# A depthwise and pointwise convolution layer on eight cores: another order of the calls in one strip

## The chip, the cores and the metric

The kernel runs on all eight cores of one Trainium2 chip. Each core computes 4 of the 32 images and talks to no other core. The time of a run is that of its slowest core, in microseconds (us). A core has five engines that run side by side, each through its own list of instructions in a fixed order, and that wait for each other by semaphores: TensorE (PE, matrix products), VectorE (DVE), ScalarE (ACT), GpSimd (POOL) and SyncE (SP, which here issues loads and stores). PEld is TensorE's loading of weights. Transfers (DMA) are issued by SP and POOL and carried out by 16 DMA engines that the queues of the core share.

## What is computed

For each image x (256 channels of 64 x 64 points, float32):

```python
edge = relu(bn(dwconv3x3(x, edge_w)))                  # one 3x3 filter per channel
att = sigmoid(relu(mean(x) @ fc1_w.T) @ fc2_w.T)       # one factor per image and channel
out = bn1(einsum(concat([x * att, edge]), fusion_w) + fusion_b)   # 512 -> 256 channels
out = dwconv3x3(out, deform_w)                         # again one 3x3 filter per channel
out = bn2(einsum(out, balance_w) + balance_b)          # 256 -> 256 channels
result = out * x
```

## The kernel before

An image is cut into 4 strips of 16 rows, so a core has 16 strips, numbered k = 0 to 15. The 256 channels are two chunks, c = 0 and c = 1, of 128 partitions each. x stays in a ring of 8 strips (`xring`) that also takes the result. Each strip passes through five stages, and the work on one strip lies over about four steps of the program:

- `conv1(k, c, n, n+1)` on VectorE: tap n of the first 3x3 filter, added in PSUM (`acc1`, one accumulator per chunk). The first taps of chunk 0 are matrix products with a diagonal on TensorE (`conv`); chunk 1 is begun by ScalarE (`begin_acc1`). The tap to the right is computed by ScalarE (`side1_out`) and added by GpSimd (`add_side1`). Then ScalarE applies bn and relu (`edge_out`). From strip 1 on, VectorE has 6 taps in chunk 0 and 7 in chunk 1; the other calls in its list find no tap and do nothing. The last tap writes `edge`.
- `w1(k, u)` on TensorE: the product that mixes x and edge, in four quarters u (output chunk u // 2, half u % 2), into two PSUM halves `prod`. ScalarE copies each out with bn (`mix_out(k, u)`) into `mix`.
- The second 3x3 filter on `mix`: ScalarE begins the one shared accumulator `acc2` with the centre tap (`begin_acc2`), VectorE adds three taps (`conv2`; the third writes `y`), and five side taps are ScalarE's (`side_out(k, n, c)`, n = 0 to 4), each into a tile of `terms`.
- The five side terms are added up outside VectorE. `sum_a` (L801) is a DMA that adds two tiles onto two others, 1 MB in all. `sum_c` (L811) is a DMA that adds one of these onto the other, 512 KB; it waits for `sum_a` to land. The fifth term is written into a tile that `sum_a` has read, so `side_out(k, 4, c)` waits for it too. `sum_d` (L821) is a GpSimd addition of the fifth, after `sum_c`. `finish_y` (L831) is a GpSimd addition of the sum to `y`. Strip 14 has four side terms in each chunk and strip 15 has two; VectorE takes the rest.
- `w2(k, u)` on TensorE (L388): the last product, into the same `prod`; `times_x(k, u)` on VectorE (L704) adds the bias and multiplies by x; SP stores the strip.

At the first strip of an image TensorE and ScalarE also compute the attention (`squeeze`, `hide`, `excite`, `attend`), from sums of x that ScalarE takes (`sum_middle`, `sum_end`, two per strip).

Each engine has a function `step(k)` that lists its calls for one step, written out by hand, and runs it for k = 0 to 17. In step k VectorE works at conv1 of strip k + 1, conv2 of strip k - 1 and times_x of strip k - 2; TensorE at w1(k), w2(k - 2) and the diagonals for strip k + 2. An engine can't pass by a call that waits. TensorE's list in a step is w1(k, 0 to 3), w2(k - 2, 0), then a product for conv, w2(k - 2, 1), w2(k - 2, 2), a product, w2(k - 2, 3) and two products. `w2(k - 2, 0)` needs y of both chunks; `w2(k - 2, 2)` and `w2(k - 2, 3)` wait until times_x 0 and 1 have emptied `prod`.

Below, "strip k - 1's a-sum of chunk 0" is what `sum_a(k - 1, 0)` starts.

## Time and profile before

| | |
|---|---|
| median of three runs | 485.41 us (484.6 to 485.92) |
| the profiled execution | 486.22 us |
| its span on the slowest core (core 5) | 484.3 us; the eight cores lie between 477.6 and 484.3 |
| VectorE busy | 421.5 us, 87% of the span |
| TensorE busy | 423.3 us, 87%, at a mean granted clock of 0.96 on this core |
| ScalarE busy | 363.0 us, 75% |
| GpSimd busy | 271.6 us, 56% |
| DMA engines | POOL's transfers 54.8% of the 16 engines' span, SP's 20.6% |

The span runs from the first to the last instruction of the core; the time of the run is 1.9 us longer. Busy shares are means over the whole span. The chain of waits is the work that ended last, followed back from the end: at each step to what released it. For VectorE a step runs from its first conv1 instruction to the next step's, and two of these starts give its length.

### The profile page before, as it was taken

To read this page: it belongs to the slowest core of one execution; us is meant where nothing else is said; L and a number is where in the kernel's file an instruction comes from. 1 tells how busy PE (TensorE), PEld (TensorE's weight loads), DVE (VectorE), ACT (ScalarE), POOL (GpSimd) and SP (SyncE) were. 2 spreads that over 40 slices of the span, in tenths; PEclk is the share of its full clock that TensorE was granted. 3 is DMA by queue.
4 is the path that set the end of the run, shared out by engine and by line. 5 is a ranking of instruction groups with operands and counts; after the bars stand their busy time and mean duration, and the time that the engine had idled before them with its cause. 6 is when DMAs were issued, how large, how long until landed. Compare 5 with 4: busy or idle time off the path is not lost.

```text
span 484.3 us, 3641 instructions; the slowest of 8 cores (477.6 to 484.3 us)
## 1 busy us (share of the span) xinstructions
PE 423.3 (87%) x1004; PEld 182.0 (38%) x1004; DVE 421.5 (87%) x397; ACT 363.0 (75%) x404; POOL 271.6 (56%) x165
## 2 busy tenths in 40 slices
PE   3959897899899979997998989899899999897456
PEld 1424342343443434443443434344343434343122
DVE  2489899999899989999699999989899999965872
ACT  1075799997988978898787979889888888884300
POOL 1000327775849575756648575776659495863710
PEclk9989998999999989999899999999999999999577
DMA  7980068788898979798887979896858888787823
GB/s 176 267 321 1 1 113 146 131 181 220 179 225 171 214 170 230 168 206 204 172 215 131 232 166 224 180 214 120 200 104 173 175 173 174 144 202 147 190 70 116
DMA packets 23044, 82.88 MB, mean 171 GB/s; under 512 B 2400, under 2 KB 2416, under 8 KB 23024
## 3 DMA queue, kind: packets, MB, share of 16 engines
q0 software_dynamic: 12768, 48.24, 54.8%
q1 hardware_dynamic: 10256, 34.41, 20.6%
q8 instruction: 8, 0.13, 0.1%
q14 instruction: 12, 0.10, 0.1%
HBM read 17.63 MB, written 16.78 MB: 71 GB/s over the span
## 4 chain that ended last, share of the span: by engine, by line
DMA 26%; DVE 24%; issue 18%; ACT 11%; PE 11%; POOL 8%; SPq 1%; POOLq 1%; ACTq 0%; DVEq 0%
DMA terms<-terms 23%; DVE ps_acc L663 15%; PE ps_prod L388 7%; ACT terms L510 7%; POOL y L831 4%; DVE ps_acc L688 4%; ACT edge L458 3%; PE ps_acc L277 3%; DMA xring<-in_x 3%; DVE xring L704 2%; DVE y L688 2%; POOL edge L791 2%; POOL terms L801 1%; DVE edge L663 1%; SPq L216 1%
## 5 line engine op out<-in xcount | busy, mean ns | idle before, releaser
L663 DVE SCALAR_TENSOR_TENSOR ps_acc<-xring,prm,ps_acc 128x1008 f32<-128x1008 f32 (+3 forms) x173 | 207.3, 1252 | 5.6 <-ACT ps_acc L447 3.4
L510 ACT ACTIVATE terms<-mix,prm 128x1024 f32<-128x1024 f32 x152 | 165.8, 1138 | 10.1 <-DMA terms<-terms 10.1
L388 PE MATMUL ps_prod<-y,w_all 128*128 128x512 f32 x256 | 129.8, 636 | 36.6 <-POOL y L831 32.7
L344 PE MATMUL ps_prod<-edge,w1e 128*128 128x512 f32 x256 | 122.0, 598 | 5.3 <-ACT edge L458 5.3
L330 PE MATMUL ps_prod<-xring,w1x_att 128*128 128x512 f32 x256 | 121.1, 597 | 0.3 <-ACT mix L482 0.3
L791 POOL TENSOR_TENSOR edge<-edge,term 128x1008 f32<-128x1008 f32 x30 | 74.3, 2725 | 52.0 <-DVE edge L663 52.0
L688 DVE SCALAR_TENSOR_TENSOR ps_acc<-mix,prm,ps_acc 128x1024 f32<-128x1024 f32 x72 | 92.5, 1284 | 5.2 <-ACT ps_acc L496 4.2
L388 PEld LDWEIGHTS ps_prod<-y,w_all 128*128 128x128 f32 x256 | 49.5, 202 | 109.2 <-issue 59.4
L831 POOL TENSOR_TENSOR y<-y,terms 128x1024 f32<-128x1024 f32 x32 | 83.3, 2602 | 12.2 <-DVE y L688 10.2
L821 POOL TENSOR_TENSOR terms<-terms 128x1024 f32<-128x1024 f32 x28 | 75.7, 2703 | 15.9 <-DMA terms<-terms 15.9
L277 PE MATMUL ps_acc<-xring,diag 128*128 128x504 f32 (+1 forms) x152 | 77.0, 629 | 8.2 <-DMA xring<-in_x 8.2
L704 DVE SCALAR_TENSOR_TENSOR xring<-ps_prod,bn,xring 128x512 f32<-128x512 f32 x64 | 47.9, 748 | 32.8 <-PE ps_prod L388 32.8
L344 PEld LDWEIGHTS ps_prod<-edge,w1e 128*128 128x128 f32 x256 | 48.3, 190 | 67.4 <-issue 58.8
L330 PEld LDWEIGHTS ps_prod<-xring,w1x_att 128*128 128x128 f32 x256 | 49.0, 192 | 63.0 <-issue 59.1
L801 POOL DMA_DIRECT2D terms<-terms x32 | 43.0, 1343 | 52.7 <-ACT terms L510 47.9
L482 ACT ACTIVATE mix<-ps_prod,bn 128x512 f32<-128x512 f32 x64 | 49.5, 773 | 27.4 <-PE ps_prod L344 24.0
L811 POOL DMA_DIRECT2D terms<-terms x30 | 27.1, 904 | 67.9 <-DMA terms<-terms 67.6
L458 ACT ACTIVATE edge<-edge,bn 128x1024 f32<-128x1024 f32 x32 | 39.4, 1233 | 27.0 <-DVE edge L663 23.5
L496 ACT ACTIVATE ps_acc<-mix,prm 128x1024 f32<-128x1024 f32 x32 | 35.5, 1109 | 23.0 <-DVE y L688 22.9
L277 PEld LDWEIGHTS ps_acc<-xring,diag 128*128 128x128 f32 x152 | 30.5, 204 | 44.8 <-issue 44.7
L663 DVE SCALAR_TENSOR_TENSOR edge<-xring,prm,ps_acc 128x1024 f32<-128x1024 f32 x32 | 40.9, 1278 | 0.6
L688 DVE SCALAR_TENSOR_TENSOR y<-mix,prm,ps_acc 128x1024 f32<-128x1024 f32 x32 | 40.8, 1275 | 0.2
(46 smaller groups left out, 115.1 us busy)
## 6 DMA issues: line engine op xcount, KB each, us to landing
terms<-terms POOLq DMA_DIRECT2D x30, 1024.0 KB, 8.3
xring<-in_x SPq DMA_DIRECT2D x32, 512.0 KB, 7.2
terms<-terms POOLq DMA_DIRECT2D x32, 512.0 KB, 4.6
out<-xring SPq DMA_DIRECT2D x30, 512.0 KB, 4.5
out<-xring SPq DMA_DIRECT2D x4, 256.0 KB, 2.0
w1x<-in_w_t SPq DMA_DIRECT2D x1, 256.0 KB, 15.1
w1e<-in_w_t SPq DMA_DIRECT2D x1, 256.0 KB, 14.2
w_all<-in_w_t SPq DMA_DIRECT2D x1, 256.0 KB, 15.2
```

Of the source, the lines that this page charges most:

```text
L277: mm = nc.tensor.matmul(in_rows(acc1[c][:, at:at + rows * WIDTH])[:, :, col:col + cols], diag[:, c, n, :], x_rows(k, c, half * HALF_ROWS + ...
L330: mm = nc.tensor.matmul(prod[:, u % 2, :], w1x_att[:, (k // STRIPS) % 2, cc, (u // 2) * P:(u // 2 + 1) * P], x_half(k, 2 * cc + u % 2), st ...
L344: mm = nc.tensor.matmul(prod[:, u % 2, :], w1e[:, cc, (u // 2) * P:(u // 2 + 1) * P], edge[:, k % 2, cc, half * HALF:(half + 1) * HALF], s ...
L388: mm = nc.tensor.matmul(prod[:, u % 2, :], w2_all[:, cc, o * P:(o + 1) * P], y[:, k % 2, cc, half * HALF:(half + 1) * HALF], start=(cc == ...
L458: nc.scalar.activation(strip, strip, ACT.Relu, bias=bn[:, 1, c:c + 1], scale=bn[:, 0, c:c + 1]).then_inc(edge_ready[c], 1)
L510: nc.scalar.activation(in_rows(terms[:, c, k % TERM_BUFS, TERM_HOME[n], :]), mix_rows(k, c, tap), ACT.Copy, scale=prm[:, at:at + 1]).then_ ...
L663: nc.vector.scalar_tensor_tensor(out=home, in0=x_rows(k, c, top + dy, rows, col + dx, cols), scalar=prm[:, at:at + 1], in1=acc, op0=ALU.mu ...
L688: nc.vector.scalar_tensor_tensor(out=in_rows(home), in0=mix_rows(k, c, tap), scalar=prm[:, at:at + 1], in1=in_rows(acc2[:]), op0=ALU.mult, ...
L704: nc.vector.scalar_tensor_tensor(out=x_half(k, u), in0=prod[:, u % 2, :], scalar=shift[:, 4 + o:5 + o], in1=x_half(k, u), op0=ALU.add, op1 ...
L791: nc.gpsimd.tensor_tensor(strip, strip, term1_rows(c), ALU.add).then_inc(side1_added[c], 1)
L821: nc.gpsimd.tensor_tensor(tiles[:, 0, :], tiles[:, 0, :], tiles[:, 1, :], ALU.add).then_inc(summed[c]["d"], 1)
L831: nc.gpsimd.tensor_tensor(y[:, k % 2, c, :], y[:, k % 2, c, :], terms[:, c, k % TERM_BUFS, 0, :], ALU.add).then_inc(y_ready[c], 1)
```

## The change

Only the order of the calls in `step(k)` is changed, on ScalarE, VectorE and GpSimd. No call, size or wait is added or removed. TensorE, SP and what stands ahead of the loop are as before. Calls whose strip does not exist, and calls without a tap, do nothing wherever they stand.

```diff
--- before.py
+++ after.py
@@ -538,33 +538,33 @@
                     sum_x(k, c)
 
             def step(k):
+                begin_acc1(k + 2, 0)
                 side_out(k - 1, 3, 0)
-                sum_middle(k + 3, 0)
                 begin_acc2(k - 1, 0)
                 mix_out(k, 0)
-                sum_middle(k + 3, 1)
                 side_out(k - 1, 0, 1)
-                mix_out(k, 1)
-                side1_out(k + 1, 0)
-                begin_acc1(k + 2, 0)
                 side_out(k - 1, 1, 1)
                 side_out(k - 1, 2, 1)
+                mix_out(k, 1)
+                sum_middle(k + 3, 0)
+                side_out(k - 1, 3, 1)
+                side1_out(k + 1, 0)
                 mix_out(k, 2)
+                sum_middle(k + 3, 1)
+                side1_out(k + 1, 1)
+                mix_out(k, 3)
+                sum_end(k + 4, 0)
+                begin_acc2(k - 1, 1)
+                sum_end(k + 4, 1)
                 side_out(k - 1, 4, 0)
-                side_out(k - 1, 3, 1)
-                side1_out(k + 1, 1)
-                sum_end(k + 4, 0)
-                mix_out(k, 3)
-                begin_acc2(k - 1, 1)
+                side_out(k, 0, 0)
                 begin_acc1(k + 2, 1)
-                edge_out(k + 1, 0)
-                sum_end(k + 4, 1)
-                side_out(k, 0, 0)
                 side_out(k, 1, 0)
                 hide(k + 1)
-                edge_out(k + 1, 1)
+                edge_out(k + 1, 0)
                 attend(k + 1)
                 side_out(k, 2, 0)
+                edge_out(k + 1, 1)
                 side_out(k - 1, 4, 1)
 
             edge_out(0, 0)
@@ -708,40 +708,40 @@
             def step(k):
                 conv1(k + 1, 1, 0, 1)
                 conv1(k + 1, 0, 0, 1)
+                conv1(k + 1, 1, 1, 2)
                 conv1(k + 1, 0, 1, 2)
-                conv1(k + 1, 1, 1, 2)
+                conv1(k + 1, 1, 2, 3)
                 conv1(k + 1, 0, 2, 3)
-                conv1(k + 1, 1, 2, 3)
+                conv2(k - 1, 0, 0, 1)
                 conv1(k + 1, 0, 3, 4)
                 conv1(k + 1, 1, 3, 4)
                 conv1(k + 1, 0, 4, 5)
+                conv2(k - 1, 0, 1, 2)
                 conv1(k + 1, 0, 5, 6)
                 conv1(k + 1, 1, 4, 5)
-                conv2(k - 1, 0, 0, 1)
-                conv2(k - 1, 0, 1, 2)
-                conv1(k + 1, 1, 5, 6)
                 conv2(k - 1, 0, 2, 3)
-                conv1(k + 1, 1, 6, 7)
                 conv2(k - 1, 0, 3, 4)
                 conv2(k - 1, 0, 4, 5)
+                conv2(k - 1, 0, 5, 6)
                 conv1(k + 1, 0, 6, 7)
-                conv2(k - 1, 0, 5, 6)
+                conv1(k + 1, 1, 5, 6)
                 times_x(k - 2, 0)
                 conv2(k - 1, 0, 6, 7)
-                conv2(k - 1, 0, 7, 8)
-                conv1(k + 1, 1, 7, 8)
+                conv1(k + 1, 1, 6, 7)
                 conv2(k - 1, 1, 0, 1)
                 times_x(k - 2, 1)
+                conv2(k - 1, 0, 7, 8)
+                conv1(k + 1, 0, 7, 8)
                 conv2(k - 1, 1, 1, 2)
                 times_x(k - 2, 2)
+                conv1(k + 1, 1, 7, 8)
                 conv2(k - 1, 1, 2, 3)
                 conv2(k - 1, 1, 3, 4)
                 conv2(k - 1, 1, 4, 5)
                 conv2(k - 1, 1, 5, 6)
                 conv2(k - 1, 1, 6, 7)
-                conv1(k + 1, 0, 7, 8)
+                conv2(k - 1, 1, 7, 8)
                 times_x(k - 2, 3)
-                conv2(k - 1, 1, 7, 8)
 
             diagonals()
             reduce_x(3, 0)
@@ -833,16 +833,16 @@
                                         ).then_inc(y_ready[c], 1)
 
             def step(k):
+                sum_a(k - 1, 1)
+                finish_y(k - 2, 1)
+                add_side1(k + 1, 0)
                 sum_c(k - 1, 0)
-                finish_y(k - 2, 1)
-                sum_a(k - 1, 1)
-                add_side1(k + 1, 0)
                 add_side1(k + 1, 1)
+                sum_c(k - 1, 1)
                 sum_d(k - 1, 0)
-                sum_c(k - 1, 1)
                 sum_a(k, 0)
+                finish_y(k - 1, 0)
                 sum_d(k - 1, 1)
-                finish_y(k - 1, 0)
 
             for k in range(TOTAL + 2):
                 step(k)
```

GpSimd (POOL), one step in the middle of the program, first before and then in the changed kernel. L801 is sum_a, L811 sum_c, L791 add_side1, L821 sum_d and L831 finish_y; the waits name the chunk by their last digit.

```order
L811 DMA terms<-terms 128x1024 [waits summed_a0,side_ready0]
L831 TENSOR_TENSOR y<-y,terms 128x1024 [waits summed_d1,acc2_tap1,summed_c1,summed_a1]
L801 DMA terms<-terms 128x2x1024 [waits side_ready1]
L791 TENSOR_TENSOR edge<-edge,term 128x16x63 [waits acc1_tap0,side1_ready0]
L791 TENSOR_TENSOR edge<-edge,term 128x16x63 [waits acc1_tap1,side1_ready1]
L821 TENSOR_TENSOR terms<-terms 128x1024 [waits summed_c0,side_ready0]
L811 DMA terms<-terms 128x1024 [waits summed_a1,side_ready1]
L801 DMA terms<-terms 128x2x1024 [waits side_ready0]
L821 TENSOR_TENSOR terms<-terms 128x1024 [waits summed_c1,side_ready1]
L831 TENSOR_TENSOR y<-y,terms 128x1024 [waits summed_d0,acc2_tap0,summed_c0,summed_a0]
```

```order
L801 DMA terms<-terms 128x2x1024 [waits side_ready1]
L831 TENSOR_TENSOR y<-y,terms 128x1024 [waits summed_d1,acc2_tap1,summed_c1,summed_a1]
L791 TENSOR_TENSOR edge<-edge,term 128x16x63 [waits acc1_tap0,side1_ready0]
L811 DMA terms<-terms 128x1024 [waits summed_a0,side_ready0]
L791 TENSOR_TENSOR edge<-edge,term 128x16x63 [waits acc1_tap1,side1_ready1]
L811 DMA terms<-terms 128x1024 [waits summed_a1,side_ready1]
L821 TENSOR_TENSOR terms<-terms 128x1024 [waits summed_c0,side_ready0]
L801 DMA terms<-terms 128x2x1024 [waits side_ready0]
L831 TENSOR_TENSOR y<-y,terms 128x1024 [waits summed_d0,acc2_tap0,summed_c0,summed_a0]
L821 TENSOR_TENSOR terms<-terms 128x1024 [waits summed_c1,side_ready1]
```

The a-sum of chunk 1 (L801 that waits for side_ready1) now stands ahead of finish_y of chunk 1, and finish_y no longer stands behind sum_c of chunk 0. Between the a-sum of chunk 0 and sum_c there now stand five instructions instead of two, and between that of chunk 1 and its sum_c four instead of three (the list repeats after ten rows).

ScalarE (ACT), the same step from the first mix_out (L482) to the last begin_acc2 (L496). L510 is side_out, L470 side1_out.

```order
L482 ACTIVATE mix<-ps_prod,bn 128x8x64 [waits acc2_tap0,w1_done]
L510 ACTIVATE terms<-mix,prm 128x1024 [waits y_ready1,mix_ready1]
L482 ACTIVATE mix<-ps_prod,bn 128x8x64 [waits acc2_tap0,w1_done]
L470 ACTIVATE term<-xring,prm 128x1008 [waits side1_added0,x_loaded5_0]
L510 ACTIVATE terms<-mix,prm 128x1024 [waits mix_ready1] x2
L482 ACTIVATE mix<-ps_prod,bn 128x8x64 [waits acc2_tap1,w1_done]
L510 ACTIVATE terms<-mix,prm 128x1024 [waits summed_a0,mix_ready0]
L510 ACTIVATE terms<-mix,prm 128x1024 [waits mix_ready1]
L470 ACTIVATE term<-xring,prm 128x1008 [waits side1_added1,x_loaded5_1]
L482 ACTIVATE mix<-ps_prod,bn 128x8x64 [waits acc2_tap1,w1_done]
L496 ACTIVATE ps_acc<-mix,prm 128x1024 [waits acc2_tap0,mix_ready1]
```

```order
L482 ACTIVATE mix<-ps_prod,bn 128x8x64 [waits acc2_tap0,w1_done]
L510 ACTIVATE terms<-mix,prm 128x1024 [waits y_ready1,mix_ready1]
L510 ACTIVATE terms<-mix,prm 128x1024 [waits mix_ready1] x2
L482 ACTIVATE mix<-ps_prod,bn 128x8x64 [waits acc2_tap0,w1_done]
L510 ACTIVATE terms<-mix,prm 128x1024 [waits mix_ready1]
L470 ACTIVATE term<-xring,prm 128x1008 [waits side1_added0,x_loaded5_0]
L482 ACTIVATE mix<-ps_prod,bn 128x8x64 [waits acc2_tap1,w1_done]
L470 ACTIVATE term<-xring,prm 128x1008 [waits side1_added1,x_loaded5_1]
L482 ACTIVATE mix<-ps_prod,bn 128x8x64 [waits acc2_tap1,w1_done]
L496 ACTIVATE ps_acc<-mix,prm 128x1024 [waits acc2_tap0,mix_ready1]
L510 ACTIVATE terms<-mix,prm 128x1024 [waits summed_a0,mix_ready0]
L510 ACTIVATE terms<-mix,prm 128x1024 [waits y_ready0,mix_ready0]
```

Three side terms of chunk 1 now stand between the first two mix_out and the fourth right after the second. The fifth term of chunk 0, which waits for summed_a0, stands behind begin_acc2 instead of ahead of the last mix_out.

VectorE (DVE), the beginning of the same step. L663 is conv1 (its accumulator ends in the chunk's number, or it writes edge), L688 conv2.

```order
L663 SCALAR_TENSOR_TENSOR ps_acc_1<-xring,prm,ps_acc_1 128x16x63 [waits x_loaded5_1,acc1_begun1]
L663 SCALAR_TENSOR_TENSOR ps_acc_0<-xring,prm,ps_acc_0 128x16x63 [waits x_loaded5_0,acc1_begun0]
L663 SCALAR_TENSOR_TENSOR ps_acc_0<-xring,prm,ps_acc_0 128x1024 [waits acc1_tap0]
L663 SCALAR_TENSOR_TENSOR ps_acc_1<-xring,prm,ps_acc_1 128x1024 [waits acc1_tap1]
L663 SCALAR_TENSOR_TENSOR ps_acc_0<-xring,prm,ps_acc_0 128x16x63 [waits acc1_tap0]
L663 SCALAR_TENSOR_TENSOR ps_acc_1<-xring,prm,ps_acc_1 128x16x63 [waits acc1_tap1]
L663 SCALAR_TENSOR_TENSOR ps_acc_0<-xring,prm,ps_acc_0 128x16x63 [waits x_loaded6_0,acc1_tap0]
L663 SCALAR_TENSOR_TENSOR ps_acc_1<-xring,prm,ps_acc_1 128x16x63 [waits acc1_tap1]
L663 SCALAR_TENSOR_TENSOR ps_acc_0<-xring,prm,ps_acc_0 128x16x63 [waits x_loaded6_0,acc1_tap0]
L663 SCALAR_TENSOR_TENSOR edge<-xring,prm,ps_acc_0 128x1024 [waits w1_done,x_loaded6_0,acc1_tap0]
L663 SCALAR_TENSOR_TENSOR ps_acc_1<-xring,prm,ps_acc_1 128x16x63 [waits x_loaded6_1,acc1_tap1]
L688 SCALAR_TENSOR_TENSOR ps_acc<-mix,prm,ps_acc 128x1024 [waits acc2_begun]
```

```order
L663 SCALAR_TENSOR_TENSOR ps_acc_1<-xring,prm,ps_acc_1 128x16x63 [waits x_loaded5_1,acc1_begun1]
L663 SCALAR_TENSOR_TENSOR ps_acc_0<-xring,prm,ps_acc_0 128x16x63 [waits x_loaded5_0,acc1_begun0]
L663 SCALAR_TENSOR_TENSOR ps_acc_1<-xring,prm,ps_acc_1 128x1024 [waits acc1_tap1]
L663 SCALAR_TENSOR_TENSOR ps_acc_0<-xring,prm,ps_acc_0 128x1024 [waits acc1_tap0]
L663 SCALAR_TENSOR_TENSOR ps_acc_1<-xring,prm,ps_acc_1 128x16x63 [waits acc1_tap1]
L663 SCALAR_TENSOR_TENSOR ps_acc_0<-xring,prm,ps_acc_0 128x16x63 [waits acc1_tap0]
L688 SCALAR_TENSOR_TENSOR ps_acc<-mix,prm,ps_acc 128x1024 [waits acc2_begun]
L663 SCALAR_TENSOR_TENSOR ps_acc_0<-xring,prm,ps_acc_0 128x16x63 [waits x_loaded6_0,acc1_tap0]
L663 SCALAR_TENSOR_TENSOR ps_acc_1<-xring,prm,ps_acc_1 128x16x63 [waits acc1_tap1]
L663 SCALAR_TENSOR_TENSOR ps_acc_0<-xring,prm,ps_acc_0 128x16x63 [waits x_loaded6_0,acc1_tap0]
L688 SCALAR_TENSOR_TENSOR ps_acc<-mix,prm,ps_acc 128x1024 [waits acc2_tap0]
L663 SCALAR_TENSOR_TENSOR edge<-xring,prm,ps_acc_0 128x1024 [waits w1_done,x_loaded6_0,acc1_tap0]
```

The taps of the two chunks now alternate throughout, and the first conv2 instruction of chunk 0 is the 7th of the step instead of the 12th, the second the 11th instead of the 13th.

## Rows read from the trace of the kernel before

**Rows 1.** The page, part 1: busy us, share of the span, instructions.

```profile
PE 423.3 (87%) x1004; PEld 182.0 (38%) x1004; DVE 421.5 (87%) x397; ACT 363.0 (75%) x404; POOL 271.6 (56%) x165
```

**Rows 2.** Waits, 60 to 430 us: who for whom, us, times, longest.

```profile
POOL terms L811 <- DMA terms<-terms: 57.5, 24, 7.5
...
PE ps_prod L388 <- POOL y L831: 17.4, 9, 2.6
...
DVE xring L704 <- PE ps_prod L388: 14.5, 18, 2.1
...
DVE ps_acc L688 <- ACT ps_acc L496: 3.7, 3, 2.4
```

**Rows 3.** Chain of waits, 283 to 338 us: start, us, what.

```profile
294.84 2.18 ACT terms L510 x2
...
297.44 10.92 DMA terms<-terms
...
309.56 2.69 POOL y L831
...
312.29 1.92 PE ps_prod L388 x2
```

**Rows 4.** Timeline, ACT, PE, POOL, step 10: start, us, instruction [idle before].

```profile
299.25 0.78 ACT L482 ACTIVATE mix<-ps_prod,bn 128x512 f32<-128x512 f32 x1 [0.20 <-PE ps_prod L344]
...
302.69 0.78 ACT L482 ACTIVATE mix<-ps_prod,bn 128x512 f32<-128x512 f32 x1 [0.57 <-PE ps_prod L344]
...
304.40 2.18 ACT L510 ACTIVATE terms<-mix,prm 128x1024 f32<-128x1024 f32 x2
...
309.35 1.02 PE L388 MATMUL ps_prod<-y,w_all 128*128 128x512 f32 x2
...
311.87 1.57 POOL L801 DMA_DIRECT2D terms<-terms  x1
```

**Rows 5.** Timeline of DVE: first instruction of steps 2 and 11 to 14, and the last of 14.

```profile
78.54 10.55 DVE L663 SCALAR_TENSOR_TENSOR ps_acc<-xring,prm,ps_acc 128x1008 f32<-128x1008 f32 x9
...
322.69 10.43 DVE L663 SCALAR_TENSOR_TENSOR ps_acc<-xring,prm,ps_acc 128x945 f32<-128x945 f32 x9
...
349.36 1.26 DVE L663 SCALAR_TENSOR_TENSOR ps_acc<-xring,prm,ps_acc 128x1008 f32<-128x1008 f32 x1
...
375.47 10.83 DVE L663 SCALAR_TENSOR_TENSOR ps_acc<-xring,prm,ps_acc 128x1008 f32<-128x1008 f32 x9
...
400.99 10.55 DVE L663 SCALAR_TENSOR_TENSOR ps_acc<-xring,prm,ps_acc 128x1008 f32<-128x1008 f32 x9
...
425.45 0.75 DVE L704 SCALAR_TENSOR_TENSOR xring<-ps_prod,bn,xring 128x512 f32<-128x512 f32 x1
```

**Rows 6.** Timeline of DVE in two narrow windows of step 13: pairs of taps.

```profile
375.47 2.44 DVE L663 SCALAR_TENSOR_TENSOR ps_acc<-xring,prm,ps_acc 128x1008 f32<-128x1008 f32 x2
...
376.64 2.59 DVE L663 SCALAR_TENSOR_TENSOR ps_acc<-xring,prm,ps_acc 128x1008 f32<-128x1008 f32 x2
```

**Rows 7.** Busy time by stretch, step 10: PE, PEld, DVE, ACT, POOL, clock, DMA share, GB/s.

```profile
294.80:322.69 27.89, 25.97 (x58) 11.13 (x57) 25.30 (x25) 24.85 (x28) 18.74 (x11) 0.94 0.85 193
```

**Rows 8.** Timeline of DVE and ACT, step 1 and the last strips.

```profile
74.70 1.29 DVE L688 SCALAR_TENSOR_TENSOR ps_acc<-mix,prm,ps_acc 128x1024 f32<-128x1024 f32 x1 [1.10 <-ACT ps_acc L496]
...
435.69 1.14 ACT L510 ACTIVATE terms<-mix,prm 128x1024 f32<-128x1024 f32 x1
...
441.34 0.75 DVE L704 SCALAR_TENSOR_TENSOR xring<-ps_prod,bn,xring 128x512 f32<-128x512 f32 x1 [7.53 <-PE ps_prod L388]
...
459.07 0.75 DVE L704 SCALAR_TENSOR_TENSOR xring<-ps_prod,bn,xring 128x512 f32<-128x512 f32 x1 [1.62 <-PE ps_prod L388]
...
462.49 0.75 DVE L704 SCALAR_TENSOR_TENSOR xring<-ps_prod,bn,xring 128x512 f32<-128x512 f32 x1 [1.47 <-PE ps_prod L388]
```

**Rows 9.** Chain of waits from 420 us to the end: start, us, what.

```profile
427.94 8.29 DMA terms<-terms
...
439.73 8.30 DMA terms<-terms
```

## The prediction

> **What bounds the kernel now.** I read the page's first part, then the waits of the middle of the run, the chain of waits, and the timelines of one step. By busy shares TensorE and VectorE tie at 87%, with ScalarE at 75% [rows 1]. The reader is to see that none of them is full, so some chain of waits must set the step. The waits between 60 and 430 us name it: GpSimd's sum_c waited 57.5 us for summing transfers, TensorE 17.4 us for GpSimd's finish_y, and VectorE 14.5 us for TensorE's last product, plus 3.7 us for ScalarE's begin_acc2 [rows 2]. Only VectorE's waits are near the time of the kernel; the others are their causes.
>
> Step 10, whose VectorE work begins at 294.80, shows how: ScalarE finishes side terms (294.84), the a-sum of chunk 0 starts at 297.44 and takes 10.92 us, and only then can sum_c be issued and finish_y of the strip before, queued behind it, run from 309.56 to 312.25 [rows 3]. TensorE began w2 at 309.35 with the two products of chunk 0, which the trace ends at 310.37, and needed chunk 1 then; it went on at 312.29 [rows 3, 4]. That loss of some 2 us reaches VectorE through times_x. finish_y itself had no business with this transfer: it belongs to strip 8, the a-sum to strip 9.
>
> VectorE is close behind. Steps 2 to 14 run from 78.54 to 426.11 (the last instruction at 425.45 plus 0.66 until the next could start), 347.6 us or 26.7 each. Steps 13 and 14, in the last image, took 25.52 and 25.12; step 11, which has the attention, 26.67, and step 12, right after it, 26.11 [rows 5]. So a waiting chain can win back about 1.3 us a step, and VectorE then sets the end.
>
> **The change, part by part.** S is the start of VectorE's step.
>
> *Middle of the run, the waits.* Now finish_y(k - 2, 1) stands behind sum_a(k - 1, 1) alone, which needs four side terms. These stand earlier on ScalarE: mix_out(k, 1) began at 302.69 = S + 7.9 [rows 4]; behind it come one sum over x of about 1 us and one term of 1.04 us (two in 2.18 us, the second overlapping) [rows 4], so the a-sum is issued at about S + 10.7 instead of 311.87 = S + 17.1 [rows 4]. finish_y starts some 0.8 us later and takes 2.7 us [rows 3], so it is done at S + 14.2; TensorE wanted it at 310.37 = S + 15.6. The stall is covered by 1.4 us, and by half of that if TensorE's step moves up a little against VectorE's. What is late next? sum_c(k - 1, 0) stands behind add_side1(k + 1, 0), which starts when VectorE's 12th instruction ends, about S + 14.3, and takes 2.5 us: it is issued at S + 16.9, and its a-sum, still issued at S + 2.6, lands by S + 13.6 at 10.92 us. The chunk 1 sum, issued at S + 10.7, lands by S + 21.6 at the same price; ScalarE reaches the term that awaits it at about S + 25. On ScalarE, begin_acc2(k - 1, 1) waits for VectorE's 14th instruction, done at S + 16.7, and must be done for the 18th, at S + 19.7; from there to the next mix_out(k + 1, 0) stand eleven calls of about 1.08 us, 11.9 us, ready at S + 28.7, 3.6 us into the next step, where TensorE's first quarter also ends. So both queues fit into 25 us. VectorE's 7th instruction, conv2, needs this mix_out; it comes at S + 7.1.
>
> If those waits go, each step has the length of the best of its kind. By strip in the image these are 25.12 (step 14, as 2, 6 and 10), 26.67 (11, as 3 and 7), 26.11 (12, as 4 and 8) and 25.52 (13, as 5 and 9): 4 x 25.12 + 3 x (26.67 + 26.11 + 25.52) = 335.4, or **12.2 us** less than 347.6. The attention's own wait is in these numbers and stays: squeeze still stands behind times_x(k - 2, 2), and the product for times_x(k - 2, 3) behind squeeze.
>
> *Middle, the pairs of taps.* In a step of before two taps follow each other on the same accumulator three times: taps 0 and 1 of chunk 0, its last two, and the first two of conv2. A pair on two accumulators spans 2.44 us, a pair on one 2.59 [rows 6]; by the starts it is 1.17 (375.47 to 376.64) against 1.32 (2.59 less a last instruction of 1.27). Alternating saves 0.13 to 0.15 each; with 0.13, three in each of 13 steps are **5.1 us**. The bounds are 0, if the first tap's end is awaited anyway, and 5.9. I take 5.1, as no instruction in the new list follows its own accumulator directly.
>
> The Trainium skill's page "Perfetto Trace Analysis" (section "Identifying the Most-Contended Engine") would tell VectorE's limit by its occupancy. VectorE's busy time in step 10 is 25.30 us of 27.89 [rows 7]; by the page's rule that is the floor, and this term would be nothing. The row on pairs speaks against it, since the busy time holds the later start of the second tap.
>
> *Beginning.* Steps 0 and 1 have no times_x. VectorE's wait of 1.10 us for begin_acc2 in step 1 goes [rows 8], as conv2 of chunk 0 comes earlier, and three pairs save 0.4; 0.2 comes back where conv2 waits for mix_out: **1.3 us**.
>
> *End.* After step 14 only ScalarE, GpSimd and TensorE set the pace. The a-sum of strip 14, chunk 1, started at 439.73 [rows 9]: its fourth term was begun at 435.69 [rows 8], behind the third mix_out, and the issue stood behind sum_c and finish_y. Now the term stands behind the second mix_out, and two of these are 3.44 us apart [rows 4]: it is done at about 434 and the issue follows at once. finish_y(13, 1), which ended as the issue of 439.73 began, ends near 437.4, up to 2.3 us sooner, of which TensorE's own work leaves some 1.3 (bounds 0 and 2.3): by that times_x of 441.34 [rows 8] and the step move up. The chunk 1 sums then land before they are needed (8.29 us each when alone [rows 9]), so the two waits of VectorE on TensorE, 1.62 and 1.47 us [rows 8], go; begin_acc2(15, 1), which nothing speeds up beyond that, gives 0.5 back by my estimate. Together **3.9 us**.
>
> *Sum.* 12.2 + 5.1 + 1.3 + 3.9 = 22.5 us, if nothing new is late: 486.2 - 22.5 = 463.7 on the profiled execution's own time. Two covers are thin: finish_y's and, in the step after the attention, mix_out's, which by the same walk is under 0.3 us. I give back a fifth, 4.5 us, a third of a us for each of 13 steps: 468.2. The profiled execution was 0.8 us above the median of the runs, 485.4, so the forecast is 467.4 us, put down as 468.
>
> **Rivals.**
>
> *The pairs give nothing.* The a-sum chain goes, but VectorE's steps keep the best lengths of before. For it: busy time fills these steps. Against: the two rows on pairs. Time: 467.4 + 5.1, about 473.
>
> *ScalarE becomes the bound.* In step 10 it was busy 24.85 of 27.89 us [rows 7], with some calls of the neighbour steps; a step of 25.1 leaves it about 2 us, and it still waits 2 us for conv2 of chunk 0. If these waits cost each step 0.8 us more, it is 13 x 0.8 = 10.4 on top of 467.4: 478. Against: its waits fall where its queue has work in hand.
>
> *The loop only moves.* If finish_y, now behind sum_a(k - 1, 1), waits for ScalarE's fourth term as long as it waited for the transfer, the steps stay: 485. Against: the term would have to come at S + 16 instead of S + 10.7, five calls later.
>
> *Slower: VectorE's first conv2 has lost its cover.* It stands 7th instead of 12th, due at S + 7.1 instead of S + 12.9, and everything of conv1 stands behind it. It needs begin_acc2(k - 1, 0) and mix_out(k, 0), which began at 299.25 = S + 4.45 and was done 0.7 us later [rows 4]: a cover of 2 us, before it was 7.8. Ahead of both on ScalarE stands the term that waits for the chunk 1 sum. If this lands over 17 us after its issue, instead of 8.3 to 10.9, VectorE stops for all that is beyond; from about 19 us the step is longer than before. For it: the DMA engines were busy 0.85 of step 10 [rows 7], 23.7 us of work for a step that shrinks to 25.1. At 20 us, 13 steps lose 3 us each against the 463.7: 39 us, so 502; at 19.3 it is 494. Against: the new order spreads the four transfers of a step to about S + 2.6, 10.7, 17 and 22.5, where two stood at 14.2 and 17.1.
>
> **How the numbers follow.** The forecast has 0.62, the pairs 0.12, ScalarE 0.14, the moved loop 0.05, slower 0.07. About 0.3% (1.5 us) is what a measurement of this kernel can tell from no change. The first three are faster, 0.88; the moved loop is no change, 0.05; the last is slower, 0.07. The range reaches from 460 (the full sum on the runs' median, 462.9, less 0.8 for the pairs' upper bound and the 1.3 by which the runs of before differ) to 480, past ScalarE as the bound; it leaves out the moved loop, the slower case and about 0.05 of the others. The forecast's own range is 461 to 474.
>
> **What would show it.** Right: sum_c's wait for the transfers falls from 57.5 to under 25 us, TensorE's for finish_y from 17.4 to under 4, VectorE's for TensorE from 14.5 to about 5 (the attention alone); steps of about 24.8, 26.3, 25.7 and 25.1 us; pairs of taps of 2.44 us throughout; begin_acc2(15, 0) after the last full step some 1.3 us sooner. Wrong: VectorE's wait for begin_acc2 or for mix_out grows over 5 us (cover lost); ScalarE without idle time and steps of 26 us (ScalarE); finish_y still the last thing TensorE waits for (moved loop); a-sums that take over 15 us.

## The result, and the profile after

Eight runs of the changed kernel have a median of 481.85 us (479.44 to 487.04), eight of the kernel before, run beside them, 485.34 (484.6 to 487.45): a ratio of 0.9908, 95% interval 0.9879 to 0.9938. The forecast was 468. The kernel did get faster, but by 0.9% instead of 3.6%. (Some runs of either kernel show the cores of one die at a lower granted clock and last some per cent longer; the ratios and the times of the experiments leave them out, here the one of 487.04, and where only one or two runs are left this is said and no interval stands.)

The profiled execution took 481.57 us, 4.6 less than the 486.2 of the profile before. Part 1 of its page, busy time, share and instructions by engine, answers to [rows 1]:

```profile
PE 424.8 (89%) x1004; PEld 183.0 (38%) x1004; DVE 417.6 (87%) x397; ACT 360.3 (75%) x404; POOL 271.1 (57%) x165
```

VectorE does the same 397 instructions in 3.9 us less. So much of the change works. The stretches by VectorE's timeline: step 2 starts at 77.09, 1.45 us sooner than in [rows 5]; steps 2 to 14 run from there to 423.20 (the last instruction at 422.54 plus 0.66), 346.1 us instead of 347.6; from there to the end of the span, 479.6, are 56.4 us instead of 58.2. Forecast for the three were 1.3, 17.3 (waits 12.2 and pairs 5.1) and 3.9; they are 1.45, 1.5 and 1.8. Nearly all that is missing is missing in the middle. The waits from 60 to 430 us (who for whom: us, times, longest), against [rows 2]:

```profile
POOL terms L801 <- issue: 52.0, 12, 7.0
POOL terms L801 <- ACT terms L510: 51.2, 17, 7.7
...
DVE xring L704 <- PE ps_prod L388: 18.2, 16, 2.9
PE ps_prod L388 <- POOL y L831: 14.6, 10, 2.7
...
POOL terms L811 <- DMA terms<-terms: 1.1, 1, 1.1
```

The wait that the change went for is gone: sum_c (L811) waits 1.1 us for transfers, before 57.5. In its place stands one of almost the same size, 52.0 us in 12 pieces, on the issue of an a-sum (L801). Its releaser is "issue", that is, nothing that the profile knows of. And what was to follow did not: TensorE still waits 14.6 us for finish_y (17.4 before), VectorE 18.2 us for TensorE (14.5 before). GpSimd's timeline (start, length, instruction, idle time before it and its releaser) shows the place in steps 3 to 5:

```profile
105.59 1.23 POOL L801 DMA_DIRECT2D terms<-terms  x1 [1.77 <-ACT terms L510]
...
117.14 1.22 POOL L801 DMA_DIRECT2D terms<-terms  x1 [5.59 <-issue]
117.94 2.82 POOL L831 TENSOR_TENSOR y<-y,terms 128x1024 f32<-128x1024 f32 x1
...
137.78 1.23 POOL L801 DMA_DIRECT2D terms<-terms  x1 [7.54 <-ACT terms L510]
...
147.02 1.21 POOL L801 DMA_DIRECT2D terms<-terms  x1 [3.27 <-issue]
147.81 2.81 POOL L831 TENSOR_TENSOR y<-y,terms 128x1024 f32<-128x1024 f32 x1
...
161.85 1.22 POOL L801 DMA_DIRECT2D terms<-terms  x1 [1.29 <-ACT terms L510]
...
173.61 1.22 POOL L801 DMA_DIRECT2D terms<-terms  x1 [5.83 <-issue]
```

The first L801 of each pair is the a-sum of chunk 0, the second that of chunk 1. What the second waits for by the code is ScalarE's fourth side term, and by ScalarE's timeline this was done at 114.21:

```profile
113.07 1.14 ACT L510 ACTIVATE terms<-mix,prm 128x1024 f32<-128x1024 f32 x1
```

So the second a-sum could have gone 2.9 us before it did, at 117.14. finish_y (L831) stands behind it and is done at 120.76, S + 17.6 with S = 103.12. The forecast had it done at S + 14.2 and needed by S + 15.6. The next rows, of TensorE and of VectorE, show the loss arriving:

```profile
120.81 1.65 PE L388 MATMUL ps_prod<-y,w_all 128*128 128x512 f32 x2 [2.12 <-POOL y L831]
```

```profile
122.50 0.75 DVE L704 SCALAR_TENSOR_TENSOR xring<-ps_prod,bn,xring 128x512 f32<-128x512 f32 x1 [1.97 <-PE ps_prod L388]
```

That is the chain of [rows 3] with one link replaced: an issue that is held up, where there was a wait for a transfer. The second a-sum of steps 3 to 9 goes out 9.2 to 11.8 us after the first. In step 3 the first lands 11.2 us after its issue at 105.59, which is 116.8, and the second follows 0.3 us later, at 117.14. So it is on all eight cores of this profile: between 60 and 430 us they have 90 such held issues (43.1 to 53.6 us a core), each goes about 0.3 us after the sum ahead has landed, and no other transfer of GpSimd's is then under way. In the old order sum_c stood between the two and waited for the first, so the second was issued at 311.87 [rows 4], after 297.44 + 10.92 = 308.36 [rows 3]. Before never had two 1 MB sums under way at once, and no row of it could show what happens then.

### The profile page after: what moved, and what is told of

The parts are those of the page before. It is cut to its first block, busy times and chain, and to the rows that moved or that the text cites. A ratio compares the mean times of both kernels' runs of the same rounds, so it can differ in the third digit from the quotient of the medians.

```text
span 479.6 us, 3641 instructions; the slowest of 8 cores (475.2 to 479.6 us)
## 1 busy us (share of the span) xinstructions
PE 424.8 (89%) x1004; PEld 183.0 (38%) x1004; DVE 417.6 (87%) x397; ACT 360.3 (75%) x404; POOL 271.1 (57%) x165
## 4 chain that ended last, share of the span: by engine, by line
POOL 27%; issue 26%; PE 17%; DMA 16%; DVE 11%; ACT 1%; SPq 1%; POOLq 1%; DVEq 0%
DMA terms<-terms 13%; POOL y L831 13%; POOL terms L821 10%; DVE ps_acc L663 6%; PE ps_prod L388 6%; PE ps_prod L330 4%; PE ps_prod L344 4%; POOL edge L791 4%; DMA xring<-in_x 3%; PE ps_acc L277 2%; DVE ps_acc L688 2%; DVE edge L663 1%; SPq L216 1%; POOLq L81 0%; DVE xring L704 0%
## 5 line engine op out<-in xcount | busy, mean ns | idle before, releaser
L663 DVE SCALAR_TENSOR_TENSOR ps_acc<-xring,prm,ps_acc 128x1008 f32<-128x1008 f32 (+3 forms) x173 | 207.1, 1250 | 5.3 <-ACT ps_acc L447 3.4
L510 ACT ACTIVATE terms<-mix,prm 128x1024 f32<-128x1024 f32 x152 | 166.8, 1137 | 0.0
L791 POOL TENSOR_TENSOR edge<-edge,term 128x1008 f32<-128x1008 f32 x30 | 70.0, 2333 | 60.8 <-DVE edge L663 60.8
L801 POOL DMA_DIRECT2D terms<-terms x32 | 38.8, 1213 | 108.1 <-issue 54.4
L688 DVE SCALAR_TENSOR_TENSOR ps_acc<-mix,prm,ps_acc 128x1024 f32<-128x1024 f32 x72 | 92.3, 1282 | 3.6 <-ACT ps_acc L496 3.3
L831 POOL TENSOR_TENSOR y<-y,terms 128x1024 f32<-128x1024 f32 x32 | 88.9, 2779 | 10.6 <-DVE y L688 10.4
L821 POOL TENSOR_TENSOR terms<-terms 128x1024 f32<-128x1024 f32 x28 | 73.3, 2617 | 10.4 <-DMA terms<-terms 9.1
L704 DVE SCALAR_TENSOR_TENSOR xring<-ps_prod,bn,xring 128x512 f32<-128x512 f32 x64 | 47.8, 747 | 34.5 <-PE ps_prod L388 34.2
L482 ACT ACTIVATE mix<-ps_prod,bn 128x512 f32<-128x512 f32 x64 | 49.5, 774 | 30.2 <-PE ps_prod L344 27.1
L496 ACT ACTIVATE ps_acc<-mix,prm 128x1024 f32<-128x1024 f32 x32 | 35.5, 1108 | 21.9 <-DVE y L688 21.9
L663 DVE SCALAR_TENSOR_TENSOR edge<-xring,prm,ps_acc 128x1024 f32<-128x1024 f32 x32 | 40.7, 1273 | 0.2
L688 DVE SCALAR_TENSOR_TENSOR y<-mix,prm,ps_acc 128x1024 f32<-128x1024 f32 x32 | 40.7, 1273 | 0.2
L811 POOL DMA_DIRECT2D terms<-terms x30 | 33.1, 1104 | 5.4 <-DMA terms<-terms 5.3
## 6 DMA issues: line engine op xcount, KB each, us to landing
w1x<-in_w_t SPq DMA_DIRECT2D x1, 256.0 KB, 15.1
```

The source lines that it names most:

```text
L482: nc.scalar.activation(rows, in_rows(prod[:, u % 2, :]), ACT.Identity, bias=bn[:, 1, 2 + o:3 + o], scale=bn[:, 0, 2 + o:3 + o]).then_inc(m ...
L510: nc.scalar.activation(in_rows(terms[:, c, k % TERM_BUFS, TERM_HOME[n], :]), mix_rows(k, c, tap), ACT.Copy, scale=prm[:, at:at + 1]).then_ ...
L663: nc.vector.scalar_tensor_tensor(out=home, in0=x_rows(k, c, top + dy, rows, col + dx, cols), scalar=prm[:, at:at + 1], in1=acc, op0=ALU.mu ...
L688: nc.vector.scalar_tensor_tensor(out=in_rows(home), in0=mix_rows(k, c, tap), scalar=prm[:, at:at + 1], in1=in_rows(acc2[:]), op0=ALU.mult, ...
L704: nc.vector.scalar_tensor_tensor(out=x_half(k, u), in0=prod[:, u % 2, :], scalar=shift[:, 4 + o:5 + o], in1=x_half(k, u), op0=ALU.add, op1 ...
L791: nc.gpsimd.tensor_tensor(strip, strip, term1_rows(c), ALU.add).then_inc(side1_added[c], 1)
```

## Experiments

**Theory A.** The launch reserves 1024 bytes of each partition for the descriptors of GpSimd's transfers, the orders that it leaves for the DMA engines (the last argument of the call that makes the program). Those of two 1 MB sums don't fit into that at once, and GpSimd, all of its queue with it, stands at the second issue until the first is through. **Rivals**: the hold-up is of another kind (the DMA engines, a count of transfers, ScalarE's order), or it is there but the rest of the forecast was wrong as well.

### More room for descriptors, in both kernels

```diff
-                    dynamic_dma_scratch_size=1024)
+                    dynamic_dma_scratch_size=4096)
```

For the changed kernel:

> The changed kernel with one number changed: 4096 instead of 1024 bytes per partition reserved for the descriptors of GpSimd's transfers. In the changed kernel's trace GpSimd stands 52.0 us in 12 waits ahead of an a-sum (L801) with nothing that the profile names as releaser, up to 7.0 us each, about until the a-sum issued 10 to 12 us before has landed. Theory A (no room): the descriptors of two a-sums do not fit at once, so the second can't be issued until the first is through. Then these waits fall under 5 us in all, TensorE's wait for finish_y falls from 14.6 to under 4 us, the steps of VectorE reach 24.8 to 26.3 us, and the time is 464 to 471. Theory B (the transfers themselves, or a count of transfers in flight, hold the issue): the waits stay over 40 us and the time is 480 to 484.

For the kernel before:

> The kernel before with the same number changed, 4096 instead of 1024 bytes. Theory A: in the old order the a-sum of chunk 1 is issued only behind sum_c of chunk 0, which has waited for the other a-sum to land, so there is nothing to free: 484 to 487, ratio to the kernel before within 0.3%. Theory B says the same. If it is faster by over 1%, the room already bound the kernel before, and the trace of before hid it.

The changed kernel with 4096 bytes: ratio 0.9672 (0.9634 to 0.9709), 469.36 us in the profile. The kernel before with 4096 bytes: 0.9968 (0.9934 to 1.0001), 485.42 us, with its waits for transfers and for finish_y as they were (54.4 and 15.4 us). One number of the launch is worth 12 us to the new order and nothing that is clear to the old one. Waits of the changed kernel with 4096 bytes, 60 to 430 us:

```profile
POOL terms L801 <- ACT terms L510: 81.5, 30, 8.7
...
DVE xring L704 <- PE ps_prod L388: 13.8, 5, 6.4
...
PEld ps_prod L388 <- POOL y L831: 4.6, 11, 1.4
POOL terms L811 <- DMA terms<-terms: 4.1, 1, 4.1
...
PE ps_prod L388 <- POOL y L831: 0.6, 1, 0.6
```

No L801 waits for "issue" any more, on this core or on the other seven: GpSimd is now held only by the term that it needs. TensorE's wait for finish_y is 0.6 us, and VectorE's for TensorE has 5 pieces instead of 16 (6.4 us of it, the longest, belong to the tail, so 7.4 stand against the 14.5 of before). The same step on GpSimd:

```profile
105.45 1.22 POOL L801 DMA_DIRECT2D terms<-terms  x1 [1.45 <-ACT terms L510]
...
114.31 1.22 POOL L801 DMA_DIRECT2D terms<-terms  x1 [2.92 <-ACT terms L510]
115.09 2.83 POOL L831 TENSOR_TENSOR y<-y,terms 128x1024 f32<-128x1024 f32 x1
```

The second a-sum goes 8.9 us after the first, while that is still on its way, and finish_y ends at 117.92, S + 15.1 (S = 102.78): in time, but by 0.5 us, not by the 1.4 that the prediction gave it. The starts of VectorE's steps 3 to 7, in the changed kernel with 4096 bytes:

```profile
102.78 2.31 DVE L663 SCALAR_TENSOR_TENSOR ps_acc<-xring,prm,ps_acc 128x945 f32<-128x945 f32 x2
...
129.05 1.26 DVE L663 SCALAR_TENSOR_TENSOR ps_acc<-xring,prm,ps_acc 128x1008 f32<-128x1008 f32 x1
...
154.76 1.26 DVE L663 SCALAR_TENSOR_TENSOR ps_acc<-xring,prm,ps_acc 128x1008 f32<-128x1008 f32 x1
...
179.88 1.26 DVE L663 SCALAR_TENSOR_TENSOR ps_acc<-xring,prm,ps_acc 128x1008 f32<-128x1008 f32 x1
...
204.61 1.20 DVE L663 SCALAR_TENSOR_TENSOR ps_acc<-xring,prm,ps_acc 128x945 f32<-128x945 f32 x1
```

These are steps of 26.27, 25.71, 25.12 and 24.73 us. In the changed kernel as it was given, the same starts are

```profile
103.12 1.20 DVE L663 SCALAR_TENSOR_TENSOR ps_acc<-xring,prm,ps_acc 128x945 f32<-128x945 f32 x1
...
132.16 1.26 DVE L663 SCALAR_TENSOR_TENSOR ps_acc<-xring,prm,ps_acc 128x1008 f32<-128x1008 f32 x1
...
161.07 1.26 DVE L663 SCALAR_TENSOR_TENSOR ps_acc<-xring,prm,ps_acc 128x1008 f32<-128x1008 f32 x1
...
211.04 1.20 DVE L663 SCALAR_TENSOR_TENSOR ps_acc<-xring,prm,ps_acc 128x945 f32<-128x945 f32 x1
```

29.04 and 28.91 for the first two, and 49.97 for the next two together, which is 24.99 each: these two steps are nearly undisturbed, though the issue is held up in them too (5.83 us in the first). The first sum of step 5 goes out at 161.85, S + 0.8, in step 3 at S + 2.5 and in step 4 at S + 5.6; the second follows at S + 12.5, 14.0 and 14.9. Where the first sum goes out early in VectorE's step, the hold-up is over before TensorE asks; where it goes out late, finish_y is late.

### The second remedy: finish_y ahead of the second a-sum

```diff
             def step(k):
-                sum_a(k - 1, 1)
                 finish_y(k - 2, 1)
+                sum_a(k - 1, 1)
```

> The changed kernel, but on GpSimd finish_y(k - 2, 1) stands ahead of sum_a(k - 1, 1) again; the room for descriptors stays at 1024. Theory A: finish_y no longer stands behind an issue that is held up, so TensorE's wait for finish_y falls from 14.6 to under 4 us, while GpSimd still waits some 50 us ahead of L801, now with add_side1 behind it; the time falls to 470 to 477. Rival: finish_y is late for its own reasons (its terms or sum_d), then TensorE's wait stays over 10 us and the time is 480 to 484.

Ratio 0.9665 (0.9629 to 0.9701), 469.75 us in the profile, with the 1024 bytes of the change as given. The time is a little better than expected, and one number missed: the held-up issue takes 18.9 us, not 50.

```profile
POOL terms L801 <- issue: 18.9, 7, 7.1
```

TensorE's products no longer wait for finish_y at all from 60 to 430 us. GpSimd's timeline in the same step says why:

```profile
106.43 1.23 POOL L801 DMA_DIRECT2D terms<-terms  x1 [1.19 <-ACT terms L510]
...
112.95 2.37 POOL L831 TENSOR_TENSOR y<-y,terms 128x1024 f32<-128x1024 f32 x1 [0.58 <-POOL terms L821]
117.10 1.22 POOL L801 DMA_DIRECT2D terms<-terms  x1 [1.79 <-issue]
```

finish_y runs in the time in which GpSimd would have stood still, and the second a-sum goes out 10.7 us after the first, within the span of the changed kernel. It is nearly as late in the step as there (S + 13.2 with S = 103.92, against S + 14.0), but nothing that TensorE waits for is behind it. So it was not the lateness of this transfer that cost the time, only what stood in the queue behind its issue.

Both remedies at once:

> The changed kernel with both remedies at once: 4096 bytes of descriptor room and finish_y ahead of the second a-sum in GpSimd's queue. Theory A (the whole loss is the held-up issue, and each remedy takes it away for itself): the two don't add up, ratio 0.963 to 0.970, 467 to 470 us in the profile, the issue's hold-up under 3 us and TensorE's wait for finish_y under 4 us. Rival (each remedy heals another loss, one the hold-up and one the order): the gains add up, 463 us or less, since either alone gave 12 us and the first still shows 4.6 us of TensorE's wait.

The one run that is left took 468.14 us, beside 485.26, the median of four runs of the kernel before in that comparison. Either remedy alone had 468.1 to 470.1: they don't add up, so they heal the same loss, as theory A has it. No run was at 463. In the profile, on the six cores with a granted clock of 0.961 or more, no issue is held for more than 0.2 us and TensorE's products have no wait for finish_y.

### How much room is enough

The changed kernel with 2048, 1280 and 1152 bytes, nothing else changed:

> The changed kernel with 2048 bytes of descriptor room, nothing else. Theory A (room in bytes; one a-sum fits into 1024, two don't): two fit into 2048, so the issue of the second a-sum is held up for under 5 us in all, 467 to 471 us. Rival (a share of the ring is kept free, or the third transfer in flight counts as well): a hold-up of 10 us or more is left, 473 to 480 us.

> The changed kernel with 1280 bytes of descriptor room, a quarter more. Theory A with an a-sum that takes over 640 bytes of it: the hold-up stays as with 1024 bytes, 45 to 60 us between 60 and 430 us, and 478 to 483 us in all. If an a-sum takes 640 bytes or less, so that it is 1024 by little that is lacking: the hold-up goes, 467 to 471 us. If the hold-up hung on the size of the ring in another way (shorter by as much as there is more room): something between, 473 to 478 us.

> The changed kernel with 1152 bytes of descriptor room, half way between the 1024 that hold the issue up and the 1280 that don't. Theory A (two a-sums and nothing else must fit, each over 512 and at most 640 bytes): either all of the hold-up (over 40 us between 60 and 430 us, 478 to 483 us) if an a-sum takes over 576 bytes, or none (under 5 us, 466 to 471 us) if it takes less. Rival (the hold-up shrinks with the room): about half, 20 to 35 us, 472 to 477 us.

With 2048 bytes no run is left, so there is no time; the six cores of its profile with a granted clock of 0.961 or more had spans of 463.0 to 466.3 us, and none of the eight shows an issue held up in its list of waits. With 1280 bytes: 467.40 us, with 1152: 468.41, one run each, and in both L801 waits for ScalarE alone (81.3 and 81.4 us, 30 times each). With 1152 bytes:

```profile
POOL terms L801 <- ACT terms L510: 81.4, 30, 8.8
```

The edge is sharp: 1024 bytes have the whole hold-up, 1152 have none of it, not half as the rival had it. Nor is it the number of transfers: in the changed kernel as it was given, sum_c of chunk 0 goes out in step 3 at 122.34, without a hold-up, while the second a-sum, issued at 117.14, still has 2.7 us to its landing (7.9 us after its issue). A sum of 1 MB and one of 512 KB are allowed together, two of 1 MB are not. If only the two sums have to fit, and the traces show no third transfer in the held issues, one takes more than 512 and at most 576 bytes.

By the Trainium skill, page "DMA: Bandwidth & Descriptors" (sections "Terms", "The descriptor swizzle" and "SWDGE vs HWDGE vs iDMA"), GpSimd writes descriptors of 16 bytes into rings in a reserved piece of SBUF, for the source side and the target side 16 partitions each, and ends a transfer with one more descriptor on each side. By the Trainium skill, page "Collectives: The Full Stack" (section "The bandwidth ceiling: the fold count and why AG ≠ RS ≠ AR"), the reduction of a collective emits two source descriptors for each chunk. An estimate from these, if the sums here do the same and each of the 16 DMA engines has one of the 16 partitions: 256 rows of 4 KB over 16 engines are 16 pieces, so 2 x 16 + 1 = 33 descriptors or 528 bytes. No run here shows descriptors, but the estimate agrees with the runs: 528 lies between 512 and 576.

1280 bytes once more:

> The changed kernel with 1280 bytes of descriptor room once more, to have an interval for the version that costs least room. If 256 bytes more are enough everywhere (the single profile had no hold-up): ratio 0.962 to 0.970, 466 to 470 us. If it is only enough at some starts of the program: 0.97 to 0.99, with profiles between 470 and 482 us.

Two runs are left, 469.49 and 470.06 us, beside a median of 487.1 for the six of the kernel before: 0.96, without an interval. Together with 467.40 above this is the time of the version with 4096 bytes. 256 bytes more are enough, and 128 were in the one run above.

### When the room comes free

The first a-sum of a step (chunk 0) as two transfers of 512 KB, 1024 bytes of room:

```diff
+                if c == 0:
+                    for p in range(pairs):
+                        pool.dma_start(out=tiles[:, 2 * p, :], in_=tiles[:, 2 * p + 1, :], accum_op=ALU.add
+                                       ).then_inc(summed[c]["a"], 16)
+                    return
```

(The semaphore's targets for chunk 0 are doubled accordingly.)

> The changed kernel with its 1024 bytes of room, but the first a-sum of a step (chunk 0) issued as two transfers of 512 KB, one behind the other, instead of one of 1 MB. Theory A1 (room comes free transfer by transfer, as each has landed): with the first half landed the second a-sum fits, so it is held up for some 5 us less each time: 0 to 15 us in all between 60 and 430 us instead of 52, 467 to 473 us. Theory A2 (room comes free only when the whole queue ahead is through, or descriptor by descriptor so that the cut changes nothing): 40 to 55 us of hold-up stay, 478 to 483 us. One more issue on GpSimd a step (about 1.2 us) costs nothing while it waits for ScalarE anyway.

No run is left, so there is no time to compare. The slowest core of the profile still had a granted clock of 1.00 from 100 to 150 us, and shows two steps there. GpSimd's queue in the first, and ScalarE's fourth term:

```profile
105.48 1.77 POOL L805 DMA_DIRECT2D terms<-terms  x2 [1.74 <-ACT terms L512]
...
115.98 1.23 POOL L808 DMA_DIRECT2D terms<-terms  x1 [4.01 <-issue]
```

```profile
112.90 1.14 ACT L512 ACTIVATE terms<-mix,prm 128x1024 f32<-128x1024 f32 x1
```

The first half lands 7.1 us after its issue at 105.48, at 112.6, and the term is done at 114.04. With the room of the first half back by then, the second a-sum would have gone with its term. It went at 115.98, 0.3 us after the second half had landed (at 115.7). So it is in all 50 held issues of the eight cores: each goes about 0.3 us after the second half's landing. That is against A1. Two cores kept a granted clock of 0.954 and 0.964, with spans of 479.0 and 473.6 us; they show 34.2 and 30.0 us of hold-up in 10 waits each, more than A1 allowed and less than A2 did. So the landing of what is ahead gives the room back, but that of the first half alone did not help. Whether room only comes back with the whole queue ahead, or the free room has to lie in one piece, no run separates.

### VectorE's order by itself

VectorE's new list in the kernel before, all else as before:

> The kernel before with the changed order on VectorE alone. If the a-sum chain sets the steps of before, VectorE's own 0.39 us a step (alternating taps) show only where VectorE sets the step, in the last image: 483 to 485, ratio 0.995 to 1.000. If the earlier conv2 alone already frees the chain, 476 to 480. If the first conv2 has lost its cover, VectorE waits over 5 us more for begin_acc2 and mix_out, and it is slower than 487.

Ratio 1.0028 (0.9989 to 1.0067): no gain, a small miss of the expectation. The waits, 60 to 430 us:

```profile
POOL terms L811 <- DMA terms<-terms: 53.4, 19, 7.6
...
DVE xring L704 <- PE ps_prod L388: 21.4, 15, 3.2
```

While the chain of sums sets the step, a shorter list mostly waits longer: VectorE's busy time falls from 421.5 to 417.3 us, and its wait for TensorE on this core is 21.4 us instead of 14.5 [rows 2]. This core is the slowest by 5.8 us; the other seven have 12.9 to 16.8 us, against 10.8 to 14.7 on the eight cores of before, so the growth is smaller than this one pair of numbers says. The steps without such a wait do have the new lengths (24.73 instead of 25.12).

The other way round, the changed kernel with 4096 bytes and VectorE's old list:

> The changed kernel with 4096 bytes of room, but VectorE's calls in the order of the kernel before; ScalarE's and GpSimd's new orders stay. If the pairs of taps were priced rightly (3 pairs a step at 0.13 us, on a path that the waits no longer cover): steps about 0.4 us longer, some 5 us in all, 474 to 476 us in the profile, ratio 0.976 to 0.984. If the pairs are hidden as in the run of the kernel before with VectorE's order alone (which gave nothing): 468 to 471 us, ratio 0.965 to 0.970. Over 478: VectorE's old order also kept waits of its own that the new one removes.

The one run that is left took 472.21 us, 4.8 more than the changed kernel with 1280 bytes (467.40) and 4.1 more than with both remedies (468.14) in the same comparison. That is between what the two theories expected. The steps separate it. Starts of steps 3 and 7 with VectorE's old list, and then with the new one (1152 bytes):

```profile
103.76 1.20 DVE L663 SCALAR_TENSOR_TENSOR ps_acc<-xring,prm,ps_acc 128x945 f32<-128x945 f32 x1
...
207.17 1.20 DVE L663 SCALAR_TENSOR_TENSOR ps_acc<-xring,prm,ps_acc 128x945 f32<-128x945 f32 x1
```

```profile
103.03 1.20 DVE L663 SCALAR_TENSOR_TENSOR ps_acc<-xring,prm,ps_acc 128x945 f32<-128x945 f32 x1
...
204.86 1.21 DVE L663 SCALAR_TENSOR_TENSOR ps_acc<-xring,prm,ps_acc 128x945 f32<-128x945 f32 x1
```

Four steps last 103.41 us against 101.83, 0.395 each: three pairs at 0.13, as the prediction priced them, 5.1 us over 13 steps. Some of that is given back in the steps with the attention. With the old list they last 26.66 us each; with the new one 26.27, or in some runs 27.6 to 27.9 (the last section has the cause). From step 2 to 14 the run with 4096 bytes has 333.8 us and two such long steps, the old list 336.4.

## Why the prediction was wrong, step by step

**The step that failed** is in "Middle of the run, the waits": *"so the a-sum is issued at about S + 10.7"*, with *"finish_y starts some 0.8 us later"*. The term it needs was done at S + 11.1 (114.21 less 103.12), close to that; the issue came at S + 14.0. The same step stands once more in "End": *"it is done at about 434 and the issue follows at once"*. In both places an issue was counted as free once its semaphore was there, while the prediction itself had the two sums overlap, from S + 10.7 to S + 13.6, and never asked whether before shows such an overlap. It doesn't. That made it an operation that no row covers, and it should have had bounds: no wait, or a wait until the first sum has landed at S + 13.6, which gives finish_y done at S + 17.1, 1.5 us too late for TensorE. Measured: the first sum landed at S + 13.7, the second was issued at S + 14.0, and finish_y was done at S + 17.6.

With that one obstacle taken away, the rest can be held against the run with 4096 bytes. Its profile gains 486.2 - 469.36 = 16.8 us; the prediction, with its fifth given back, had 18.0.

- **The waits and the pairs, 12.2 + 5.1 = 17.3.** Measured 347.6 - 333.8 = 13.8; two attention steps of 27.6 instead of 26.3 us hold 2.7 of the difference. Steps of "about 24.8, 26.3, 25.7 and 25.1" came as 24.73, 26.27, 25.71 and 25.12. As the change was given, the same sum came to 1.5.
- **The pairs by themselves.** VectorE's busy time is 421.5 us before [rows 1], 417.6 in the changed kernel, for the same instructions. The Trainium skill, page "Perfetto Trace Analysis" (section "Identifying the Most-Contended Engine"), calls occupancy a fair measure of how close VectorE is to its roofline; the prediction took this as a floor, 25.30 us of busy time for step 10 [rows 7]. That step lasted 24.73 us in the run with 4096 bytes, 0.57 less: here busy time itself depended on the order, so it was a fair measure but no floor.
- **The beginning, 1.3.** Measured 1.45 (1.0 with 4096 bytes).
- **The end, 3.9.** Measured 1.8 in the changed kernel, and 2.1 even with 4096 bytes. The waits did go: until the times_x ahead of the last four, the run with 4096 bytes is 40.7 us behind step 14's end, before 44.1, so 3.4 were won. Then 1.3 were lost in TensorE's last 14 products, which ran at a lower granted clock (last section). That begin_acc2(15, 0) would come 1.3 us sooner was wrong: VectorE's first conv2 after step 14 starts 2.4 us behind its end in both.
- **The given-back fifth, 4.5.** It was meant for small covers that fail in every step. Those held; the loss came from somewhere else and was three times as large.

**The rivals.** Pairs that give nothing, ScalarE as the bound and the lost cover of conv2 did not happen: VectorE's only wait for begin_acc2 from 60 to 430 us is one of 2.3 us, behind step 14. Nearest came "the loop only moves", at 0.05: finish_y does wait behind sum_a(k - 1, 1) again, nearly as long as it had waited behind the transfer. But that rival looked for it in ScalarE's fourth term and, finding that in time, was given up.

## What to carry to other kernels

Where a change lets two transfers of the software queue overlap that never did, look for a row in which they overlap; if there is none, the issue itself is an unknown with the first one's landing as its upper bound, and everything behind it in that engine's queue pays. In a list of waits, several us of a releaser "issue" ahead of a transfer can be such a hold-up; whether it ends as the transfer ahead lands, here 0.3 us after it, tells. The remedies are cheap and equal here: enough room for the descriptors of both transfers (1152 bytes a partition instead of 1024), or the urgent call ahead of the issue instead of behind it.

## What the runs showed of the hardware

**TensorE's clock after a short gap is not the same from run to run.** In the attention step TensorE waits about 2.1 us before squeeze. The stretches of that gap and of the products behind it, with 4096 bytes and then with 1152 (length, busy us of PE, PEld, DVE, ACT and POOL, then PE's granted clock, DMA share, GB/s):

```profile
225.60:227.70 2.10, 0.00 (x0) 0.01 (x1) 2.10 (x4) 1.70 (x2) 2.10 (x3) 1.00 0.64 209
...
228.20:231.40 3.20, 3.20 (x7) 0.96 (x4) 0.56 (x1) 1.29 (x2) 1.16 (x1) 0.58 1.07 224
```

```profile
225.80:228.00 2.20, 0.06 (x2) 0.06 (x2) 2.20 (x4) 1.75 (x2) 2.20 (x3) 1.00 0.55 223
...
228.40:230.40 2.00, 2.00 (x10) 0.74 (x6) 0.62 (x1) 1.29 (x2) 1.23 (x1) 1.00 1.04 199
```

The same gap, but once the granted clock behind it is 0.58, most of it at the lower level of 1.2 GHz, and once 1.00: four products of 3.31 us against 1.98, and a step of 27.60 us against 26.28. The products behind the gap are those that VectorE's times_x waits for. That is the scatter of 1.3 to 1.6 us in the attention steps: step 11 with 1152 bytes, 27.93 us, has 3.65 us for its four products. The end has the same: TensorE idles about 6 us for the last finish_y, and then does its last 14 products, before and with 4096 bytes, in

```profile
472.86 7.98 PE L388 MATMUL ps_prod<-y,w_all 128*128 128x512 f32 x14 [5.94 <-POOL y L831]
```

```profile
454.68 9.31 PE L388 MATMUL ps_prod<-y,w_all 128*128 128x512 f32 x14 [6.07 <-POOL y L831]
```

at a mean granted clock of 0.79 and 0.67 there. These 1.3 us are the part of the end's gain that was won and lost again. That a tighter kernel meets this more often was not tried.

**Too little descriptor room stops all of GpSimd's queue** at the issue, for up to 7.0 us on the core shown, until about 0.3 us after the transfer ahead has landed, and the profile has no releaser for it.
